# A recommendation tower on eight cores: the order of the gather loop's units, block 0's layer and the late weight loads

## The chip, the cores and the metric

The kernel runs on the 8 cores of one Trainium2 chip, each with 256 of the 2048 samples. The time is device microseconds of the slowest core. Engines: PE (TensorE), DVE (VectorE), ACT (ScalarE), POOL (GpSimd) and SP, whose queue only starts DMAs here.

## The reference

For each sample 26 embedding rows of 64 are looked up. Each row is projected to 128 (`Ws`) and layer-normed; the 26 fields are mixed to 32 (`Wsi`) and layer-normed over those 32; with the projected dense input that makes 33 vectors of 128. All their pairwise products (528) go through `Wl` and a third layer norm; then come three dense layers:

```python
y = layer_norm(jnp.einsum('bnd,ed->bne', sparse_t, Ws), gs, bs)
y = layer_norm(jnp.einsum('bne,pn->bep', y, Wsi), gsi, bsi)
T = jnp.concatenate([x[:, None, :], jnp.swapaxes(y, 1, 2)], axis=1)
Z = jnp.einsum('bnd,bmd->bnm', T, T)
out = layer_norm(Z[:, TRIL_I, TRIL_J] @ Wl.T, gl, bl)      # 384 of 512 kept
h = relu(concat([out, dense]) @ W_top1 + b1); h = relu(h @ W_top2 + b2); y = h @ W_top3
```

## The kernel before, in words

**Gathers.** The 256 x 26 rows of a core are 26 tiles of 128 row pairs; each tile takes two indirect DMAs (halves h = 0, 1), 52 in all, issued by POOL. Gather g waits until gather g-2 has landed (lines 382 to 393). Every tile has its own place in `rows`, so no gather ever waits for the arithmetic.

**Units.** The tiles are grouped in nine units: two tiles, then eight times three. A unit k passes through these steps, each a helper with a wait on a semaphore at its head. PE `turn_rows` (transposes, line 405), ACT `copy_et`, PE `times_gram` (413), DVE `times_rows`, `sum_rows`, `row_variance`, ACT `row_sd`, DVE `row_reciprocal`, `normalize_rows`: the norm of each row. PE `over_fields` (426, 434), ACT `u_high`, DVE `u_low`, PE `project` (446 to 455): the mixed fields, as a high and a low part. ACT `square`, DVE `sum_squares`, ACT `y_deviation`, DVE `normalize_y` (into `feat`): the second norm. PE `pairs` (469), ACT `copy_z`, PE `select` (484 to 490), ACT `z_high`, DVE `z_low`: the pair products as rows of `zt`. Most buffers between the steps are single: `p_t`, `p_q`, `p_u`, `p_y`, `p_z`, `p_s` in PSUM, `ut_high`, `ut_low`, `y_sq`, `prod` in SBUF.

**Order.** Each engine works off one list written by hand, and an instruction that waits holds all behind it. In the list of PE (lines 606 to 668) unit j's `turn_rows` runs one round ahead, `times_gram(j)` is followed by `over_fields(j-1)`, `select(j-3)`, `turn_rows(j+1)`, `project(j-1)`, `pairs(j-2)`: three units are under way at once. The first units stand outside the loop, with `fold_parts` and `fold_sum` (a correction of `wl` from the biases) and the products of `keep_clock`, whose result nobody reads.

**Layer.** When the units of a block of 128 samples are through (units 0 to 4 for block 0), `layer(n, part)` multiplies `zt` by `wl`: three parts of nine products into `p_b` (545). Block 0's three parts stand after the loop. `layer_variance`, `layer_deviation`, `normalize_layer` give `z_hat`, `turn_z_hat` turns it (553), `copy_hz` scales it; then `hidden_1` (558), `hidden_2` (569), `output` (577). `hidden_1` has a part over the dense input (chunks 3, 4) that needs only `w1`.

**Weights.** `wl` is loaded first thing; ACT and DVE split it into `wl_high` (721) and `wl_low` (982). SP loads `w1` and `w2` once the last gather has landed.

## Time and profile before

| | |
|---|---|
| median of 3 runs | 152.43 us (152.39 to 152.76) |
| profiled execution | 153.25 us, slowest core 6 with a span of 151.6 us |
| spans of the 8 cores | 146.9 to 151.6 us, mean granted clock of PE 0.830 to 0.886 |
| busy on core 6 | PE 105.7 us (70%), DVE 67.8, ACT 43.5, POOL 51.5 |
| gathers | 52, first issue at 4.85 us, last at 100.07 us; 2.5 us from issue to landing (median) |

The span runs from the first to the last instruction of a core; the profiled execution took 1.65 us more than that of core 6. A granted clock of 1.00 is 2.4 GHz, 0.50 is 1.2 GHz. Busy PE time counts a product as longer when the clock is lower.

### The profile page before, as it was taken

What the parts mean: (1) busy time and instruction counts of PE and PEld (TensorE: products, weight loads), DVE (VectorE), ACT (ScalarE), POOL (GpSimd) and SP (SyncE); (2) the same over time, 40 slices, a digit from 0 to 9 for tenths busy, and PEclk for the clock granted to TensorE, in tenths of its full rate; (3) what the DMA queues carried; (4) which work ended last, traced back from release to release, by engine and by line L of the source; (5) the groups of instructions that cost most, each with busy time, mean ns of one, the idle gap of its engine ahead of it and who ended that gap; (6) DMA issues with size and microseconds to landing.
All of it is one profiled execution on the core that took longest, in us unless ns stands there. A gap on an engine that the chain in (4) does not pass through costs nothing.

```text
span 151.6 us, 3578 instructions; the slowest of 8 cores (146.9 to 151.6 us)
## 1 busy us (share of the span) xinstructions
PE 105.7 (70%) x1327; PEld 78.8 (52%) x1327; DVE 67.8 (45%) x165; ACT 43.5 (29%) x108; POOL 51.5 (34%) x62
## 2 busy tenths in 40 slices
PE   0390699320899992915949309905999999999994
PEld 0280542110403772813848306804878778889992
DVE  0365068463010696780495802830598364104110
ACT  3020309340300252611425203301436221400622
POOL 3504426755655563745646265420000000000000
PEclk9998579995555699995599975895599999999999
DMA  2957521001111011010110100101920000000000
GB/s 28 227 181 221 178 54 25 18 17 26 22 17 22 20 23 22 17 22 17 25 24 17 22 17 17 29 2 25 375 99 4 0 4 0 4 0 2 0 4 0
DMA packets 4179, 6.93 MB, mean 46 GB/s; under 512 B 1281, under 2 KB 2178, under 8 KB 4162
## 3 DMA queue, kind: packets, MB, share of 16 engines
q1 hardware_dynamic: 2498, 5.00, 11.1%
q0 software_dynamic: 1664, 1.71, 6.1%
q8 instruction: 11, 0.18, 0.5%
q14 instruction: 6, 0.05, 0.1%
HBM read 6.70 MB, written 0.00 MB: 44 GB/s over the span
## 4 chain that ended last, share of the span: by engine, by line
DMA 49%; PE 28%; issue 16%; POOL 3%; DVE 1%; POOLq 0%; ACT 0%; SPq 0%; DVEq 0%; ACTq 0%
DMA rows<-in_table,index 48%; PE p_b L545 9%; PE p_y L558 3%; PE p_q L558 3%; POOL rows L390 3%; PE p_s L484 3%; PE p_z L469 2%; PE p_u L426 1%; DMA row_base<-in_row_base 1%; PE p_u L569 1%; PE p_q L413 1%; PE p_y L446 1%; PE p_q L569 1%; PE p_t L569 1%; PE p_t L405 1%
## 5 line engine op out<-in xcount | busy, mean ns | idle before, releaser
L390 POOL DMA_INDIRECT rows<-in_table,index x52 | 50.3, 968 | 48.6 <-DMA rows<-in_table,index 36.9
L405 PE MATMUL p_t<-early,rows 128*128 128x128 f32 x26 | 6.3, 366 | 36.7 <-DMA rows<-in_table,index 36.7
L405 PEld LDWEIGHTS p_t<-early,rows 128*128 128x128 f32 x26 | 3.8, 188 | 38.5 <-issue 38.5
L867 DVE TENSOR_REDUCE y_sum<-y_sq 128x15 f32<-128x480 f32 (+2 forms) x18 | 10.4, 622 | 11.6 <-ACT y_sq L693 11.4
L676 ACT COPY et<-p_t 128x384 f32<-128x384 f32 (+1 forms) x9 | 4.2, 468 | 37.3 <-PE p_t L405 37.3
L829 DVE TENSOR_TENSOR prod<-p_q,rows 128x384 f32<-128x384 f32 (+1 forms) x9 | 4.9, 539 | 18.2 <-PE p_q L413 18.2
L693 ACT ACTIVATE y_sq<-p_y 128x480 f32<-128x480 f32 (+2 forms) x18 | 8.9, 547 | 9.3 <-PE p_y L455 9.3
L413 PE MATMUL p_q<-gram,et 128*128 128x128 f32 x52 | 11.3, 373 | 0.2 <-ACT et L676 0.2
L413 PEld LDWEIGHTS p_q<-gram,et 128*128 128x128 f32 x52 | 9.3, 263 | 3.3 <-issue 3.0
L876 DVE TENSOR_TENSOR feat<-p_y,y_rs 128x480 f32<-128x480 f32 (+2 forms) x18 | 10.5, 627 | 0.9
L847 DVE RECIPROCAL rs_e<-sd_e 128x6 f32<-128x6 f32 (+1 forms) x9 | 1.7, 188 | 19.8 <-ACT sd_e L681 19.8
L484 PE MATMUL p_s<-zs,early 128*32 128x72 f32 (+9 forms) x288 | 10.1, 290 | 0.0
L687 ACT CAST ut_high<-p_u 128x480 fp32r<-128x480 f32 (+2 forms) x9 | 4.8, 537 | 16.6 <-PE p_u L434 16.6
L426 PE MATMUL p_u<-w_tile,rows_n 128*128 128x160 f32 x48 | 9.3, 332 | 0.3 <-DVE rows_n L853 0.3
L484 PEld LDWEIGHTS p_s<-zs,early 128*32 128x32 f32 x288 | 8.0, 124 | 1.1 <-issue 0.4
L469 PEld LDWEIGHTS p_z<-feat 128*32 128x32 f32 x544 | 6.6, 126 | 3.6 <-issue 3.6
L426 PEld LDWEIGHTS p_u<-w_tile,rows_n 128*128 128x128 f32 x48 | 8.2, 224 | 0.3 <-issue 0.3
L469 PE MATMUL p_z<-feat 128*32 128x34 f32 x544 | 7.7, 216 | 0.0
L583 PE MATMUL p_y<-early 128*128 128x512 f32 x10 | 6.1, 733 | 0.0
L861 DVE TENSOR_TENSOR ut_low<-p_u,ut_high 128x480 fp32r<-128x480 f32 (+2 forms) x9 | 5.6, 623 | 1.1 <-ACT ut_high L687 0.8
L446 PE MATMUL p_y<-bias_c,bias_w 64*128 64x480 f32 (+2 forms) x18 | 5.5, 588 | 0.0
L982 DVE SCALAR_TENSOR_TENSOR wl_low<-wl,pair_g,wl_high 128x512 fp32r<-128x512 f32 x8 | 5.5, 743 | 0.0
(153 smaller groups left out, 184.3 us busy)
## 6 DMA issues: line engine op xcount, KB each, us to landing
wl<-in_wl SPq DMA_DIRECT2D x3, 768.0 KB, 4.5
w<-in_w SPq DMA_DIRECT2D x2, 512.0 KB, 6.4
rows<-in_table,index POOLq DMA_INDIRECT x52, 2.5
w<-in_w SPq DMA_DIRECT2D x1, 768.0 KB, 5.0
early<-in_early SPq DMA_DIRECT2D x1, 269.5 KB, 3.2
dense<-in_dense SPq DMA_DIRECT2D x2, 128.0 KB, 3.9
later<-in_later SPq DMA_DIRECT2D x1, 229.5 KB, 5.3
ids<-in_ids SPq DMA_DIRECT2D x1, 26.0 KB, 1.8
```

The source lines that it names most:

```text
L390: pool.indirect_dma_start(out=rows[:, i, h, :], out_offset=None, in_=a["table"], in_offset=bass.IndirectOffsetOnAxis(ap=index[:, group, t, ...
L405: last = nc.tensor.transpose(p_t[:, 128 * m:128 * m + 128], rows[:, i].rearrange("r h d -> r (h d)"), eye)
L413: last = nc.tensor.matmul(p_q[:, 128 * m:128 * m + 128], et[:, k % 2, m, :], gram[:], start=True, stop=True)
L426: last = nc.tensor.matmul(p_u[:, at[m]:at[m] + NP * (WHOLE + fifth)], rows_n[:, i].rearrange("r h d -> r (h d)"), w.rearrange("r s p -> r ...
L446: nc.tensor.matmul(out, bias_w[of, :], bias_c[of].rearrange("r s c -> r (s c)")[:, 0:width], start=True, stop=False)
L469: last = nc.tensor.matmul(p_z[NP * s:NP * s + NP, SLOTS * g:SLOTS * g + SLOTS], f[:, 0:NP], f, start=True, stop=True)
L484: nc.tensor.matmul(out[NP * q:NP * q + NP, 0:chunks, groups * s:groups * s + count], eye[:, NP * s:NP * s + NP], zs[:, k % 2].rearrange("r ...
L545: last = nc.tensor.matmul(p_b[:], z[:, c, SB * n:SB * n + SB], w[:, c, :], start=part == 0 and c == 0, stop=part == 2 and c == KC - 1)
L558: last = nc.tensor.matmul(out, w1[:, c, 128 * m:128 * m + 128], hz[:, n, c, :] if c < 3 else dt_all[:, n, c - 3, :], start=start and c == ...
L693: nc.scalar.activation(y_sq[:, half * h:half * h + half].rearrange("e s p -> e (s p)"), p_y[:, 512 * h:512 * h + NP * half], ACT.Square).t ...
L867: nc.vector.tensor_reduce(y_sum[:, of], y_sq[:, of], AX, ALU.add).then_inc(y_summed, 1)
L876: nc.vector.tensor_tensor(feat[:, first:first + half, 0:NP], p_y[:, 512 * h:512 * h + NP * half].rearrange("e (s p) -> e s p", p=NP), y_rs ...
```

## The change

- Semaphores of the gathers: a ring of four instead of one per half and unit. Gather g still waits for gather g-2, and PE for the last two gathers of a unit.
- One loop over the units on each engine: in round j PE does `turn_rows(j)`, `times_gram(j)`, `pairs(j-1)`, `over_fields(j)`, `select(j-1)`, `project(j)`. `fold_sum` stands in round 1 and `keep_clock` is left twice ahead of the loop.
- Block 0's layer: parts 0 and 1 at the end of rounds 6 and 7, part 2 in round 8 behind `times_gram`; its statistics in round 8 of ACT and DVE.
- `wl_high` and `wl_low` are made two chunks a round in rounds 1 to 4.
- `w1` is loaded when units 2 and 3 have landed, `w2` after unit 4 (counting from 0).
- After the loop: the dense part of `hidden_1` of both blocks around `pairs(8)` and `select(8)`; `hidden_1(0)` ahead of `turn_z_hat(1)`, `hidden_2(0)` behind it; ACT does `relu_1(0)` before `layer_deviation(1)`.

```diff
@@ -66,6 +66,11 @@
 HALF = [sum(WHOLE + (TILES[i][1] > 0) for i in u) for u in UNITS]
 FIRST = [2 * sum(HALF[:u]) for u in range(LAST)]
 MAXH = max(HALF)
+
+RING = 4
+DEPTH = 2
+GATHERS = [(i, h) for u in UNITS for i in u for h in range(2)]
+ENDS = [2 * sum(SIZES[:u + 1]) for u in range(LAST)]
 MAXS = 2 * MAXH
 
 UNITS_OF = [next(u + 1 for u in range(LAST) if FIRST[u] + 2 * HALF[u] >= SB * (n + 1)) for n in range(NB)]
@@ -272,7 +277,7 @@
         wl_high_ready = sem("wl_high_ready")
         wl_low_ready = sem("wl_low_ready")
 
-        gathered = [[sem(f"gathered{h}_{k}") for k in range(LAST)] for h in range(2)]
+        gathered = [sem(f"gathered{r}") for r in range(RING)]
         et_put = sem("et_put")
         et_ready = sem("et_ready")
         q_done = sem("q_done")
@@ -331,6 +336,15 @@
             if count > 0:
                 eng.wait_ge(semaphore, count)
 
+        def after_gather(eng, g):
+
+            eng.wait_ge(gathered[g % RING], 16 * (g // RING + 1))
+
+        def after_rows(eng, k):
+
+            for g in range(ENDS[k] - DEPTH, ENDS[k]):
+                after_gather(eng, g)
+
         def columns_of_u(k):
 
             at, found = 0, []
@@ -357,10 +371,11 @@
                     sp.wait_ge(wl_in, 16 * (c // 3 - 1 + 1))
                 sp.dma_start(wl[:, c:c + 3], a["wl"][:, c:c + 3]).then_inc(wl_in, 16)
 
-            for h in range(2):
-                sp.wait_ge(gathered[h][LAST - 1], 16 * len(UNITS[LAST - 1]))
+            after_rows(sp, 2)
             sp.dma_start(w1[:, 0:3], a["w1"][0:USED].rearrange("(c p) m -> p c m", p=128)).then_inc(w1_in, 16)
+            after_rows(sp, 3)
             sp.dma_start(w1[:, 3:5], a["w1"][ML:ML + DD].rearrange("(c p) m -> p c m", p=128)).then_inc(w1_in, 16)
+            after_rows(sp, 4)
             sp.dma_start(w2[:], a["w2"].rearrange("(c p) m -> p c m", p=128)).then_inc(w2_in, 16)
 
             sp.wait_ge(out_ready, NB)
@@ -379,18 +394,14 @@
             nc.gpsimd.memset(feat[:, :, AT_ONE], 1.0).then_inc(set_by_pool, 1)
 
             pool.wait_ge(index_ready, 2)
-            for k in range(LAST):
-                for m, i in enumerate(UNITS[k]):
-                    group, t = TILES[i]
-                    for h in range(2):
-                        if m > 0:
-                            pool.wait_ge(gathered[h][k], 16 * m)
-                        elif k > 0:
-                            pool.wait_ge(gathered[h][k - 1], 16 * len(UNITS[k - 1]))
-                        pool.indirect_dma_start(
-                            out=rows[:, i, h, :], out_offset=None, in_=a["table"],
-                            in_offset=bass.IndirectOffsetOnAxis(ap=index[:, group, t, h:h + 1], axis=0),
-                        ).then_inc(gathered[h][k], 16)
+            for g, (i, h) in enumerate(GATHERS):
+                group, t = TILES[i]
+                if g >= DEPTH:
+                    after_gather(pool, g - DEPTH)
+                pool.indirect_dma_start(
+                    out=rows[:, i, h, :], out_offset=None, in_=a["table"],
+                    in_offset=bass.IndirectOffsetOnAxis(ap=index[:, group, t, h:h + 1], axis=0),
+                ).then_inc(gathered[g % RING], 16)
 
         POOL_SETS = 6
 
@@ -398,8 +409,7 @@
         def _(pe):
             def turn_rows(k):
 
-                for h in range(2):
-                    pe.wait_ge(gathered[h][k], 16 * len(UNITS[k]))
+                after_rows(pe, k)
                 after(pe, et_ready, k)
                 for m, i in enumerate(UNITS[k]):
                     last = nc.tensor.transpose(p_t[:, 128 * m:128 * m + 128],
@@ -560,6 +570,11 @@
                                             start=start and c == chunks[0], stop=stop and c == chunks[-1])
                 return last
 
+            def hidden_1_dense(n):
+                pe.wait_ge(w1_in, 32)
+                for m in (0, 2, 1, 3):
+                    hidden_1(n, m, (3, 4), h1_of[n][m], m == 0 or n == 1 and m == 1, False)
+
             def hidden_2(n):
                 pe.wait_ge(w2_in, 16)
                 pe.wait_ge(h1_act_ready, (4, 6)[n])
@@ -613,58 +628,43 @@
             over_fields(0)
             keep_clock(2)
             fold_parts()
-            turn_rows(1)
-            keep_clock(1)
-            times_gram(1)
-            turn_rows(2)
             pe.wait_ge(bias_chain, 9)
             project(0)
-            fold_sum()
-            for j in range(2, LAST):
+            for j in range(1, LAST):
+                turn_rows(j)
+                if j == 1:
+                    fold_sum()
                 times_gram(j)
-                over_fields(j - 1)
-                if j >= 3:
-                    select(j - 3)
-                if j + 1 < LAST:
-                    turn_rows(j + 1)
-                project(j - 1)
-                pairs(j - 2)
-
-            over_fields(LAST - 1)
-            select(LAST - 3)
-            layer(0, 0)
-            project(LAST - 1)
-            pairs(LAST - 2)
-            layer(0, 1)
-            select(LAST - 2)
-            layer(0, 2)
+                if j == LAST - 1:
+                    layer(0, 2)
+                pairs(j - 1)
+                over_fields(j)
+                select(j - 1)
+                project(j)
+                if j in (LAST - 3, LAST - 2):
+                    layer(0, j - LAST + 3)
+
+            turn_z_hat(0)
+            hidden_1_dense(0)
             pairs(LAST - 1)
-
-            pe.wait_ge(w1_in, 32)
-            hidden_1(1, 0, (3, 4), h1_of[1][0], True, False)
-            hidden_1(1, 2, (3, 4), h1_of[1][2], False, False)
+            hidden_1_dense(1)
             select(LAST - 1)
-            hidden_1(1, 1, (3, 4), h1_of[1][1], True, False)
-            hidden_1(1, 3, (3, 4), h1_of[1][3], False, False)
-            turn_z_hat(0)
             for part in range(3):
                 layer(1, part)
-
             pe.wait_ge(hz_act_ready, 3)
             for m in range(4):
-                if m == 3:
-                    turn_z_hat(1)
-                last = hidden_1(0, m, (3, 4, 0, 1, 2), h1_of[0][m], True, True)
+                last = hidden_1(0, m, (0, 1, 2), h1_of[0][m], False, m == 3)
             last.then_inc(h1_done, 1)
+            turn_z_hat(1)
+            hidden_2(0)
             pe.wait_ge(hz_act_ready, 5)
             pe.wait_ge(hz_dve_ready, 1)
             for at, m in enumerate((0, 2, 1, 3)):
                 last = hidden_1(1, m, (0, 1, 2), h1_of[1][m], False, at % 2 == 1)
                 if at % 2 == 1:
                     last.then_inc(h1_done, 1)
-            hidden_2(0)
+            output(0, out_of[0])
             hidden_2(1)
-            output(0, out_of[0])
             output(1, out_of[1])
 
         @block.scalar
@@ -773,49 +773,40 @@
             place_x(1)
             row_sd(0)
             u_high(0)
-            weights_high(range(0, RAMP))
             copy_parts()
-            copy_et(1)
-            weights_high(range(RAMP, LIN))
-            row_sd(1)
-            copy_et(2)
-            for j in range(2, LAST + 1):
-                square(j - 2, 0)
-                square(j - 2, 1)
-                if j >= 3:
-                    copy_z(j - 3)
-                y_deviation(j - 2)
-                if j == 3:
+            square(0, 0)
+            square(0, 1)
+            y_deviation(0)
+            for j in range(1, LAST):
+                copy_et(j)
+                if j <= LIN // 2:
+                    weights_high((2 * j - 2, 2 * j - 1))
+                if j == LIN // 2 + 1:
                     weights_high((LIN,))
-                u_high(j - 1)
-                if j >= 3:
-                    z_high(j - 3)
-                if j + 1 < LAST:
-                    copy_et(j + 1)
-                if j < LAST:
-                    row_sd(j)
-
-            square(LAST - 1, 0)
-            square(LAST - 1, 1)
-            copy_z(LAST - 2)
-            y_deviation(LAST - 1)
-            z_high(LAST - 2)
+                row_sd(j)
+                copy_z(j - 1)
+                u_high(j)
+                z_high(j - 1)
+                if j == LAST - 1:
+                    layer_deviation(0)
+                square(j, 0)
+                square(j, 1)
+                y_deviation(j)
+
+            copy_hz(0)
             copy_z(LAST - 1)
-            layer_deviation(0)
             z_high(LAST - 1)
-            copy_hz(0)
-
-            layer_deviation(1)
-            copy_hz(1)
             act.wait_ge(h1_done, 1)
             for m in range(4):
                 relu_1(0, m)
+            layer_deviation(1)
+            copy_hz(1)
+            relu_2(0)
             act.wait_ge(h1_done, 2)
             for m in (0, 2):
                 relu_1(1, m)
-            relu_2(0)
+            put_out(0)
             relu_2(1)
-            put_out(0)
             put_out(1)
 
         @block.vector
@@ -1017,39 +1008,30 @@
             normalize_rows(0)
             bias_rows()
             u_low(0)
-            weights_low(range(0, RAMP))
-            times_rows(1)
-            sum_rows(1)
-            row_variance(1)
-            weights_low(range(RAMP, LIN))
-            row_reciprocal(1)
-            normalize_rows(1)
-            for j in range(2, LAST + 1):
-                sum_squares(j - 2, 0)
-                sum_squares(j - 2, 1)
-                if j < LAST:
-                    times_rows(j)
-                normalize_y(j - 2)
-                if j < LAST:
-                    sum_rows(j)
-                u_low(j - 1)
-                if j < LAST:
-                    row_variance(j)
+            for j in range(1, LAST):
+                sum_squares(j - 1, 0)
+                sum_squares(j - 1, 1)
+                normalize_y(j - 1)
+                times_rows(j)
+                sum_rows(j)
+                row_variance(j)
                 if j == 2:
                     add_linear()
-                if j == 4:
+                row_reciprocal(j)
+                normalize_rows(j)
+                if j == LAST - 1:
+                    layer_variance(0)
+                u_low(j)
+                z_low(j - 1)
+                if j == LAST - 1:
+                    normalize_layer(0)
+                if j <= LIN // 2:
+                    weights_low((2 * j - 2, 2 * j - 1))
+                if j == LIN // 2 + 1:
                     weights_low((LIN,))
-                if j >= 3:
-                    z_low(j - 3)
-                if j < LAST:
-                    row_reciprocal(j)
-                    normalize_rows(j)
             sum_squares(LAST - 1, 0)
             sum_squares(LAST - 1, 1)
             normalize_y(LAST - 1)
-            z_low(LAST - 2)
-            layer_variance(0)
-            normalize_layer(0)
             z_low(LAST - 1)
             layer_variance(1)
             normalize_layer(1)
```

## Rows read from the trace of the kernel before

All rows are of core 6, the profiled core, but for group 4. Times are us; a timeline row gives start, duration, engine, line, operation, operands, count and, in brackets, the idle time ahead of it and what ended it.

**Rows 1.** The page's part 4: the chain that ended last, by engine.
```profile
DMA 49%; PE 28%; issue 16%; POOL 3%; DVE 1%; POOLq 0%; ACT 0%; SPq 0%; DVEq 0%; ACTq 0%
```

**Rows 2.** Timeline of PE, 28 to 49 us.
```profile
28.84 0.52 PE L405 MATMUL p_t<-early,rows 128*128 128x128 f32 x3 [2.63 <-DMA rows<-in_table,index]
...
30.18 0.91 PE L413 MATMUL p_q<-gram,et 128*128 128x128 f32 x6
...
38.58 0.87 PE L405 MATMUL p_t<-early,rows 128*128 128x128 f32 x3 [7.49 <-DMA rows<-in_table,index]
...
40.64 1.91 PE L530 MATMUL p_b<-wl,fold_x 32*32 32x512 f32 x2
...
48.01 1.65 PE L413 MATMUL p_q<-gram,et 128*128 128x128 f32 x6
```

**Rows 3.** The chain in order of time, 103 to 138 us: start, us, what.
```profile
104.02 0.88 PE p_t L405 x3
...
107.85 1.58 PE p_q L413 x6
...
114.36 1.05 PE p_u L426 x6
...
116.72 2.29 PE p_b L545 x9
119.01 0.42 PE p_y L446 x2
...
120.08 0.70 PE p_z L469 x54
...
130.81 6.30 PE p_b L545 x27
```

**Rows 4.** Windows of core 1: length, PE, PEld, DVE, ACT, POOL; clock, DMA share, GB/s.
```profile
73.30:76.70 3.40, 2.17 (x40) 1.40 (x40) 2.75 (x7) 1.44 (x4) 2.00 (x2) 1.00 0.10 19
76.70:83.40 6.70, 5.83 (x78) 5.14 (x78) 1.74 (x3) 1.18 (x3) 4.09 (x5) 0.50 0.11 22
```

**Rows 5.** Windows of core 6, the same columns.
```profile
59.80:65.40 5.60, 5.30 (x125) 4.47 (x125) 3.74 (x8) 2.89 (x8) 3.38 (x4) 1.00 0.10 20
98.40:104.00 5.60, 0.00 (x0) 0.01 (x1) 1.57 (x5) 0.37 (x1) 0.94 (x1) 0.90 0.08 10
104.00:109.60 5.60, 5.58 (x83) 4.46 (x84) 1.96 (x4) 2.33 (x6) 0.00 (x0) 0.50 0.72 244
```

**Rows 6.** Timeline of all engines, 112 to 118 us.
```profile
112.91 0.48 PE L455 MATMUL p_y<-ut_low,wy_high 64*128 64x480 f32 x2
112.94 0.21 ACT L681 ACTIVATE sd_e<-var_g 128x6 f32<-128x6 f32 x1 [0.35 <-DVE var_g L842]
...
113.52 1.03 ACT L693 ACTIVATE y_sq<-p_y 128x480 f32<-128x480 f32 x2 [0.37 <-PE p_y L455]
...
116.36 1.22 DVE L876 TENSOR_TENSOR feat<-p_y,y_rs 128x480 f32<-128x480 f32 x2
...
116.86 0.39 ACT L712 CAST zt_high<-p_s 128x270 fp32r<-128x270 f32 x1 [0.55 <-PE p_s L490]
```

**Rows 7.** Timeline of DVE, 24 to 34 us.
```profile
24.94 3.39 DVE L982 SCALAR_TENSOR_TENSOR wl_low<-wl,pair_g,wl_high 128x512 fp32r<-128x512 f32 x5
...
31.26 0.56 DVE L829 TENSOR_TENSOR prod<-p_q,rows 128x384 f32<-128x384 f32 x1 [2.93 <-PE p_q L413]
...
32.58 0.17 DVE L842 TENSOR_SCALAR var_g<-var_e 128x6 f32<-128x6 f32 x1
```

**Rows 8.** The chain in order of time, 10 to 34 us: two landings of gathers.
```profile
16.66 4.05 DMA rows<-in_table,index
...
31.28 2.43 DMA rows<-in_table,index
```

**Rows 9.** Timeline of DVE and ACT, 138 to 143 us.
```profile
139.32 0.68 DVE L996 TENSOR_SCALAR z_hat<-p_b,l_mv,l_rs 128x384 f32<-128x384 f32 x1
...
142.00 1.14 ACT L753 ACTIVATE h<-p_q,later 128x128 f32<-128x128 f32 x4 [0.31 <-PE p_q L558]
```

## The prediction

> **What bounds the kernel now.** I read the chain that ended last first: half of it is DMA and only 28% PE [rows 1]. Up to 104 us it is a string of gather landings, each a wait of POOL for gather g-2; behind it stand 47.6 us of almost unbroken PE work (104.0 to the span's end at 151.6). Next the timeline of PE: after the first units it sits idle until a unit lands, then works off a burst. Units 2 and 8 start at 38.58 and 104.02 [rows 2, 3], six units in 65.4 us, so a unit lands every 10.9 us. Third, the granted clock, because these bursts do not all run at one speed: PE was idle for 5.6 us ahead of 104 and then ran 5.6 us at 1.2 GHz, while the burst from 59.8 ran at 2.4 GHz throughout [rows 5]. Core 1 shows a fall without any idle stretch: PE busy 2.17 of 3.40 us in short pieces, and the 6.7 us behind it were granted 0.50 [rows 4].
>
> So two questions decide: how much PE work leaves the tail, and whether the new order still keeps pace with a unit each 10.9 us. The old order has three units under way at once, so that waits of one are filled with another. The new one has hardly that.
>
> **The tail.** From the chain, PE's work behind the last landing that the change moves ahead of it: project(6) and pairs(5), from 104.90 to 107.85, 2.95 us; over_fields(7), select(5), project(7), pairs(6) from 109.43 to 114.36, 4.93; select(6), half of the 2.36 us between 114.36 and 116.72, 1.12; layer(0,0) and layer(0,1), 2.29 each [rows 3]. Together 13.6 us. If PE comes out of layer(0,1) at the higher clock, turn_rows and times_gram, 0.88 and 1.58 us here, take 0.52 and 0.91 [rows 2, 3]: 1.0 more. New waits come in, since less work lies between dependent steps:
> - between turn_rows(8) and times_gram(8) for ACT's copy: 0.7, filled by project(6) before;
> - turn_z_hat(0): z_hat is made behind u_low(8) and z_low(7). Counted from the start of over_fields(8), z_high(7) ends after 2.36 + 0.19 + 0.39, the deviation, reciprocal and z_hat (0.68) bring it to some 4.5, while project(8) ends after 3.43 [rows 3, 6, 9]: 1.1;
> - pairs(8): 4.2 us after project(8) (below), of which turn_z_hat and the dense products fill all but 1.1;
> - layer(1,0) behind z_high(8): 0.39 and the hand-overs, 0.75 [rows 6];
> - turn_z_hat(1): z_hat(1) was ready 2.9 us after the layer (137.11 to 140.00) [rows 3, 9]. ACT now does relu_1(0) first, 1.14 us [rows 9], and that waits for hidden_1(0): 2.7 us of wait, where 3.4 us of products hid it;
> - hidden_2 and output: 0.3.
>
> Sum 6.7. The new tail from the start of unit 8 is 47.6 - 13.6 - 1.0 + 6.7 = 39.7 us.
>
> **The pace of a unit.** A round is now a chain, because PE's list is in order and turn_rows(j+1) stands behind project(j). Three links, at the higher clock:
> - *second norm of the unit before*: last product of project ends 113.39, `feat` is complete at 117.58 [rows 6]: 4.2 us. DVE does this before times_rows(j), and it outlasts turn_rows, copy and times_gram (0.52 + 0.7 + 0.91, and ACT's copy waits behind y_deviation);
> - *row norm*: prod 31.26 to the end of var_g 32.75 [rows 7], then sd 112.94 to the first product of over_fields 114.36 [rows 6, 3], with a hand-over: 3.0 us, in which pairs(j-1) fits;
> - *over_fields, select, project*: 2.36 + 1.07 (119.01 to 120.08) = 3.43 [rows 3].
>
> That is 10.65 us when PE is late, and 8.75 when it waits for a landing (1.25 + 0.91 + 0.2 in place of 4.2). Two wl_low chunks a round, 0.68 us each [rows 7], stand ahead of the next sum_squares; part fits behind z_low, 0.65 delays it: 11.3 us in rounds 2 to 5. All of these against landings each 10.9.
>
> PE is late from the start: fold_sum, 40.64 to 48.01 or 7.37 us at the lower clock [rows 2], now stands between turn_rows(1) and times_gram(1). No row shows it at the higher clock; bounds are 3.7 (half) and 7.37. Core 6 was at the higher level at 28.84 and stays busy, so I take 3.7. Sum, everything at the higher clock: 28.84 + 0.4 + 3.7 + 0.9 + 0.2 + 3.0 + 3.4 = 40.4 for the end of round 1, against unit 2's landing at 38.5. Rounds 2 to 5: 4 x 11.3 = 45.2, 85.6. Round 6: 10.65, and 2.3 for layer(0,0): 98.6. Round 7: 8.75 (the layer covers the norm) and 2.3 for layer(0,1): 109.6. Unit 8 then starts 5.6 us later than before, and the span is 109.6 + 39.7 = **149.3 us**, 2.3 less than 151.6.
>
> **The clock is what remains.** In each late round PE has two waits of some 2 us (until `feat`, and for rows_n) around 0.7 us of pairs; core 1 shows that such pieces cost the clock [rows 4]. Then over_fields, select and part of project run at 1.2 GHz. Its price: project and pairs took 2.95 us there against 1.07 + 0.70 here, a factor 1.67 [rows 3]. On 3.43 us that is between 0 and 2.3 a round. The clock came back after some 5.6 us of full work [rows 5], so I take 1.75: over_fields and select in full, a small part of project. In rounds 2 to 5 0.65 of it is already counted (wl_low then fits in). 1.0 in round 1 (select(0) is small), 4 x 1.1, 1.75 in round 6, 1.0 in round 7 behind the layer: 8.2 us. Span 157.5, execution 159.15. The profiled execution (153.25) stood 0.8 above the median of the runs, so I compare with 152.43: **158.3 us**, slower by 3.9%.
>
> The Trainium skill, "TensorE: Matmul & The Clock Gate", Part 1, speaks against this step: "For modeling, the ramp penalty is <1% of a typical kernel span". By it the 8.2 us would be at most 1.5, an estimate from that sentence and the span, and the result near no change. That is the second case below.
>
> **Parts that cost nothing here.** The ring of semaphores keeps the same g-2 rule; POOL's issues and gaps stay. The `w1` and `w2` loads (1.8 MB) now run beside gathers: a landing took 4.05 us beside the wl loads and 2.43 without [rows 8], so 0 to 1.6 us each, at most 4.8 in all. What hides it is PE's lateness of 2 to 6 us; without that it would be paid. They free nothing: before, they were issued at the last landing and first used behind the whole of block 0's layer. In SP's list only the output store stands behind their waits. The dropped keep_clock(1) lies beside a wait.
>
> **Rivals.**
> 1. *The clock holds*, chain as summed: 149.3 + 1.65 - 0.8 = 150.2, **faster**. Decides if the low-clock extra is under 0.3 us a round (2.3 us over seven rounds). For: the idle 5.6 us ahead of 104 were still granted 0.90 in the mean, so the level doesn't fall at once [rows 5]. Against: core 1's pieces [rows 4]. Chance 0.11; between it and the forecast, within 0.3% of before, 0.06.
> 2. *The gathers stay the bound*, because the engines overlap more than I see: unit 8 starts at 104.0 plus 0 to 4.8 for the loads, 104.0 + 39.7 + 0.85 = 144.6 to 149.4. Against: project(j) stands ahead of turn_rows(j+1) in one list. Chance 0.05.
> 3. *Slower still on one core*: fold_sum at the low clock (3.7 more) and the whole 2.3 in each round (3 to 4 more): 162 to 166. Core 1 was already down to 0.50 in places where core 6 was not, and the slowest of eight counts. Chance 0.18.
> 4. *Forecast*: 0.60, 153 to 162.
>
> What a measurement of this kernel can tell from no change is about 0.3%, 0.46 us. Faster: cases 1 and 2, 0.16. Same 0.06. Slower 0.78. The range leaves out the faster cases and reaches into the third: 151.9 to 166. Slower alone: 153 to 166.
>
> **What would show it.** PE's waits for gathers all but gone, and in their place waits of over_fields for rows_n and of pairs for `feat`, some 2 us each per unit; turn_rows(8) at 115 to 120 rather than 104; rounds of 11 to 13 us; the clock at 0.50 at over_fields in most rounds. The tail of 40 us is right if turn_rows(8) to the end takes 38.5 to 41.5, with a wait of 2.7 us ahead of turn_z_hat(1). The forecast is wrong if PE still waits for DMA in rounds 3 to 8, or if the granted clock in 40 to 110 us is near 1.

## The result, and the profile after

The changed kernel takes 171.81 us (median of 10 runs), the kernel before 152.6 us: a ratio of 1.110 (95% interval 1.104 to 1.116), so 11% slower, where 3.9% was forecast. In many runs here the four cores of one die take longer than the others whatever the kernel; a ratio with an interval is meant to leave such runs out, and where there were too few others a kernel's median over all its runs stands beside that of the kernel before from the same measurement, with the spans of the cores. In the four shortest of the runs, from which this ratio comes, the slowest core ended at 166.6 to 168.9 us, 5.6 to 9.4 us after the fastest.

The profiled execution took 171.52 us. Its cores (span, mean granted clock):

```profile
core 0: 164.7 us, clock 0.824
...
core 2: 170.0 us, clock 0.779
...
core 6: 161.2 us, clock 0.809
core 7: 160.3 us, clock 0.808
```

Cores 5 to 7 lie within 1 us of each other at some 161 us, the slowest, core 2, ends 9 us later. I read core 6 first, since the forecast was worked out from it. PE's starts of units (core 6; `turn_rows` is line 415 now):

```profile
29.55 0.52 PE L415 MATMUL p_t<-early,rows 128*128 128x128 f32 x3 [1.27 <-DMA rows<-in_table,index]
...
41.86 0.90 PE L415 MATMUL p_t<-early,rows 128*128 128x128 f32 x3
...
53.96 0.55 PE L415 MATMUL p_t<-early,rows 128*128 128x128 f32 x3
...
91.69 0.55 PE L415 MATMUL p_t<-early,rows 128*128 128x128 f32 x3
...
106.95 0.49 PE L415 MATMUL p_t<-early,rows 128*128 128x128 f32 x3
...
120.07 0.49 PE L415 MATMUL p_t<-early,rows 128*128 128x128 f32 x3
```

From unit 2 on no row has a wait for a gather in brackets. In the kernel before eight of the nine units had one, all but unit 3; [rows 2] shows those of units 1 and 2. Unit 8 starts at 120.07 instead of 104.02. One round of core 6, all engines, a few of its rows:

```profile
53.65 0.38 PE L465 MATMUL p_y<-ut_low,wy_high 64*128 64x480 f32 x2
...
54.18 1.03 ACT L693 ACTIVATE y_sq<-p_y 128x480 f32<-128x480 f32 x2 [0.99 <-PE p_y L465]
...
56.27 0.32 ACT L699 ACTIVATE y_sd<-y_sum,eps_col 128x30 f32<-128x30 f32 x1 [1.06 <-DVE y_sum L858]
56.50 0.46 ACT L676 COPY et<-p_t 128x384 f32<-128x384 f32 x1
...
57.14 1.22 DVE L867 TENSOR_TENSOR feat<-p_y,y_rs 128x480 f32<-128x480 f32 x2
57.21 1.62 PE L423 MATMUL p_q<-gram,et 128*128 128x128 f32 x6 [2.70 <-ACT et L676]
...
59.00 0.56 DVE L820 TENSOR_TENSOR prod<-p_q,rows 128x384 f32<-128x384 f32 x1 [0.64 <-PE p_q L423]
...
62.01 1.94 PE L436 MATMUL p_u<-w_tile,rows_n 128*128 128x160 f32 x6 [2.11 <-DVE rows_n L844]
...
66.75 0.45 PE L465 MATMUL p_y<-ut_low,wy_high 64*128 64x480 f32 x2
```

This is the chain, link by link: project of unit 2 ends at 54.0; ACT's copy stands behind y_deviation and starts at 56.50; times_gram, slower at this clock (1.62 us, 0.91 in round 8), ends after `feat` (58.36), so prod waits 0.64 for it; the row norm is 3.0 us; over_fields (1.94 for the products that took 1.05 in [rows 3]), select and project need 5.2 us, where they took 3.43. Two waits of PE, 2.70 and 2.11 us, stand between, with one stretch of products too short to fill them. The clock of these rounds (length; busy PE, PEld, DVE, ACT, POOL; clock, DMA, GB/s):

```profile
42.00:54.00 12.00, 7.59 (x126) 6.26 (x126) 7.03 (x15) 4.38 (x10) 5.66 (x6) 0.67 0.36 111
54.00:67.10 13.10, 8.29 (x127) 6.95 (x125) 7.41 (x15) 4.43 (x10) 5.66 (x6) 0.61 0.22 58
67.10:80.00 12.90, 8.27 (x127) 6.88 (x125) 7.25 (x16) 4.40 (x10) 7.53 (x8) 0.62 0.10 20
80.00:91.70 11.70, 7.28 (x120) 6.08 (x118) 6.56 (x15) 3.78 (x9) 6.41 (x7) 0.68 0.11 21
...
107.00:120.00 13.00, 9.70 (x135) 7.88 (x134) 5.91 (x12) 3.43 (x9) 0.00 (x0) 0.74 0.01 3
120.10:161.20 41.10, 31.11 (x388) 26.74 (x386) 12.50 (x28) 9.76 (x29) 0.00 (x0) 1.00 0.01 1
```

In the tail the chain shows the wait that was expected ahead of the second turn_z_hat (start, us, what):

```profile
138.29 6.54 PE p_b L555 x27
144.83 2.69 PE p_q L568 x24
...
148.75 0.19 ACT l_sd L744
...
149.30 0.69 DVE z_hat L987
...
150.13 0.30 PE p_b L563
```

hidden_1(0) ends at 147.5, PE goes on at 150.13; l_sd stands behind relu_1(0). The tail is 161.2 - 120.1 = 41.1 us, on cores 0 to 2 and 5 to 7 alike, and 42.7 and 42.8 on the other two.

The slowest core loses first in round 1. PE on core 2:

```profile
29.95 0.52 PE L415 MATMUL p_t<-early,rows 128*128 128x128 f32 x3 [1.60 <-DMA rows<-in_table,index]
30.40 1.04 PE L540 MATMUL p_b<-wl,fold_x 32*32 32x512 f32 x2
31.37 1.71 PE L538 MATMUL p_b<-parts,merge_b 128*32 128x512 f32 x2
33.01 1.91 PE L540 MATMUL p_b<-wl,fold_x 32*32 32x512 f32 x2
34.85 1.92 PE L538 MATMUL p_b<-parts,merge_b 128*32 128x512 f32 x2
...
45.78 0.55 PE L415 MATMUL p_t<-early,rows 128*128 128x128 f32 x3
```

fold_sum falls to the lower clock after its first quarter here (1.04 us for a quarter, then 1.91), and round 1 takes 15.8 us against 12.3 on core 6. So it does on cores 2, 3 and 4 (15.2 to 16.0); the other five need 11.8 to 12.4. The same is to be seen in the kernel with fewer pairs (below), on cores 2, 5 and 6. Rounds 2 to 5 then average 13.6 us on core 2 and 12.5 on core 6. The lower clock is the smaller part of that: PE is busy for 33.2 us in these four rounds on core 2 and for 31.4 on core 6, and the other 2.7 us are waits. In one of these rounds ACT starts late on what PE has written:

```profile
59.01 0.38 PE L465 MATMUL p_y<-ut_low,wy_high 64*128 64x480 f32 x2
...
60.44 1.04 ACT L693 ACTIVATE y_sq<-p_y 128x480 f32<-128x480 f32 x2
```

That is 1.04 us from the end of project to the squares. On cores 4 to 7 of this execution no unit has more than 0.16; on each of cores 0 to 3 two to four units have 0.3 to 1.6.

### The profile page after: what moved, and what is told of

It reads as the page before. It is cut to its first block, busy times and chain, and to the rows that moved or that the text cites. A ratio compares the mean times of both kernels' runs of the same rounds, so it can differ in the third digit from the quotient of the medians.

```text
span 170.0 us, 3585 instructions; the slowest of 8 cores (160.3 to 170.0 us)
## 1 busy us (share of the span) xinstructions
PE 113.5 (67%) x1325; PEld 87.3 (51%) x1325; DVE 70.7 (42%) x165; ACT 43.7 (26%) x108; POOL 51.7 (30%) x62
## 3 DMA queue, kind: packets, MB, share of 16 engines
q1 hardware_dynamic: 2498, 5.00, 10.7%
## 4 chain that ended last, share of the span: by engine, by line
PE 46%; DVE 15%; issue 14%; DMA 12%; ACT 8%; another core or an unknown queue 2%; POOL 2%; DVEq 1%; ACTq 0%; SPq 0%; POOLq 0%
DMA rows<-in_table,index 11%; PE p_u L436 8%; PE p_b L555 7%; PE p_q L423 6%; PE p_s L494 5%; DVE y_sum L858 4%; PE p_y L568 3%; DVE rows_n L844 2%; PE p_b L538 2%; PE p_y L456 2%; ACT y_sq L693 2%; DVE prod L820 2%; DVE var_e L827 2%; ACT et L676 2%; PE p_b L540 2%
## 5 line engine op out<-in xcount | busy, mean ns | idle before, releaser
L423 PE MATMUL p_q<-gram,et 128*128 128x128 f32 x52 | 12.7, 407 | 18.1 <-ACT et L676 18.1
L436 PE MATMUL p_u<-w_tile,rows_n 128*128 128x160 f32 x48 | 14.2, 458 | 13.8 <-DVE rows_n L844 11.5
L423 PEld LDWEIGHTS p_q<-gram,et 128*128 128x128 f32 x52 | 10.5, 293 | 21.6 <-issue 21.6
L436 PEld LDWEIGHTS p_u<-w_tile,rows_n 128*128 128x128 f32 x48 | 11.3, 297 | 14.6 <-issue 14.6
L858 DVE TENSOR_REDUCE y_sum<-y_sq 128x15 f32<-128x480 f32 (+2 forms) x18 | 10.4, 620 | 6.9 <-ACT y_sq L693 6.9
L820 DVE TENSOR_TENSOR prod<-p_q,rows 128x384 f32<-128x384 f32 (+1 forms) x9 | 4.9, 543 | 17.4 <-PE p_q L423 16.7
L479 PE MATMUL p_z<-feat 128*32 128x34 f32 x544 | 9.8, 228 | 2.4 <-DVE feat L867 1.2
L479 PEld LDWEIGHTS p_z<-feat 128*32 128x32 f32 x544 | 8.1, 136 | 5.1 <-issue 5.1
L494 PE MATMUL p_s<-zs,early 128*32 128x72 f32 (+9 forms) x288 | 10.2, 293 | 0.0
L415 PE MATMUL p_t<-early,rows 128*128 128x128 f32 x26 | 4.9, 296 | 7.8 <-DMA rows<-in_table,index 7.8
L681 ACT ACTIVATE sd_e<-var_g 128x6 f32<-128x6 f32 (+1 forms) x9 | 1.9, 208 | 29.5 <-DVE var_g L833 27.1
L415 PEld LDWEIGHTS p_t<-early,rows 128*128 128x128 f32 x26 | 2.9, 145 | 10.2 <-issue 10.0
L965 DVE TENSOR_TENSOR zt_low<-p_s,zt_high 128x270 fp32r<-128x270 f32 (+2 forms) x9 | 3.8, 425 | 10.1 <-ACT zt_high L712 10.1
L712 ACT CAST zt_high<-p_s 128x270 fp32r<-128x270 f32 (+2 forms) x9 | 3.4, 374 | 10.2 <-PE p_s L500 7.4
```

Source lines behind the costliest of these rows:

```text
L415: last = nc.tensor.transpose(p_t[:, 128 * m:128 * m + 128], rows[:, i].rearrange("r h d -> r (h d)"), eye)
L423: last = nc.tensor.matmul(p_q[:, 128 * m:128 * m + 128], et[:, k % 2, m, :], gram[:], start=True, stop=True)
L436: last = nc.tensor.matmul(p_u[:, at[m]:at[m] + NP * (WHOLE + fifth)], rows_n[:, i].rearrange("r h d -> r (h d)"), w.rearrange("r s p -> r ...
L479: last = nc.tensor.matmul(p_z[NP * s:NP * s + NP, SLOTS * g:SLOTS * g + SLOTS], f[:, 0:NP], f, start=True, stop=True)
L494: nc.tensor.matmul(out[NP * q:NP * q + NP, 0:chunks, groups * s:groups * s + count], eye[:, NP * s:NP * s + NP], zs[:, k % 2].rearrange("r ...
L820: nc.vector.tensor_tensor(prod[:, 0:m].rearrange("r g d -> r (g d)"), p_q[:, 0:D * m], rows[:, tiles[0]:tiles[-1] + 1].rearrange("r t h d ...
```

## The experiments

The theory: a round is one string of dependent steps on three engines; PE is late from round 1 on; the clock falls in its waits. The rivals: the early loads, the clock alone, and later the place of the layer, fold_sum, and something particular to the slowest cores.

**The loads alone, in the kernel before.**

`after_unit(k)`, not shown, waits for both halves of unit k.

```diff
-            for h in range(2):
-                sp.wait_ge(gathered[h][LAST - 1], 16 * len(UNITS[LAST - 1]))
...
+            after_unit(2)
             sp.dma_start(w1[:, 0:3], ...)
+            after_unit(3)
             sp.dma_start(w1[:, 3:5], ...)
+            after_unit(4)
             sp.dma_start(w2[:], ...)
```

> The kernel before with only the early loads of w1 and w2 (after units 2, 3 and 4). Theory (the chain of a unit is what costs; the loads are hidden by PE's lateness): here the gathers are the bound, so the loads show: 0 to 4.8 us longer, I expect 1.5 (ratio 1.00 to 1.03). Rival (the loads beside the gathers cause the loss of the changed kernel, 17 us): ratio 1.05 or more.

Ratio 1.025 (1.012 to 1.039): 3.9 us, inside the bounds of 0 to 4.8 but more than twice my 1.5. Where the gathers are the bound, 1.8 MB beside them cost nearly the whole upper bound. That is a quarter of the changed kernel's loss at most.

**The changed kernel with late loads.**

```diff
-            after_rows(sp, 2)
+            after_rows(sp, LAST - 1)
...
-            after_rows(sp, 3)
...
-            after_rows(sp, 4)
```

> The changed kernel with w1 and w2 loaded when the last gather has landed, as before. Theory: PE was late by far more than the loads cost, so the time stays within 1% of the changed kernel's (ratio to before 1.10 to 1.12). Rival (the loads disturb the slowest cores): ratio 1.06 or less.

Median 170.71 us beside 153.65, a quotient of 1.11. Unit 8 starts at 118.4 to 126.5 us, as late as with early loads (119.2 to 128.9). In the changed kernel the loads are hidden, and the rival falls.

**Products in PE's waits.** `fill(bank, n)` issues n products of 128x128 whose result nobody reads.

```diff
+                if 2 <= j < LAST - 1:
+                    fill(p_z, 5)
                 times_gram(j)
...
                 pairs(j - 1)
+                if 2 <= j < LAST - 1:
+                    fill(p_u, 6)
                 over_fields(j)
```

> The changed kernel with products whose result nobody reads in PE's two waits of rounds 2 to 7: 5 of 128x128 between turn_rows and times_gram, 6 between pairs and over_fields. Theory (about half of the excess is the lower clock at times_gram, over_fields, select and project, some 2 to 3 us a round): clock of the loop near 1, rounds of 10.7 to 11.5 us, ratio to before 1.02 to 1.06. Rival (the chain costs the same at either clock): ratio 1.10 or more, as the products only add work.

Median 172.87 us beside 153.65: no gain in the time, which is the rival's number, though its reason falls with the rounds below. The cores part: cores 0 to 3 end at 155.6 to 157.0 with a clock of 0.93 to 0.95, cores 4 to 7 at 163.7 to 172.4. On cores 0 to 3 eleven of the sixteen rounds 2 to 5 took 10.7 to 11.3 us, five 11.5 to 12.1; round 1, which got no products, took 15.6 to 16.1.

**The same with products in round 1 as well.**

```diff
+                if j == 1:
+                    pe.wait_ge(x_placed, NB)
+                    fill(p_z, 6)
                 turn_rows(j)
...
-                if 2 <= j < LAST - 1:
+                if j < LAST - 1:
                     fill(p_u, 6)
```

> changed_fill with 6 products ahead of turn_rows(1) and 6 behind pairs(0) as well. Theory (the sum at the higher clock throughout was right but for the tail): round 1 takes 12 us instead of 16, rounds 2 to 5 10.7 to 11, cores without gaps end at 151 to 153 us. Rival: round 1 stays at 15 to 16.

Round 1 takes 11.7 to 11.8 us on cores 0 to 3, and they end at 150.8 to 153.3. Their rounds 2 to 5 take 10.4 to 12.4 us, 11.4 in the mean; on cores 1 to 3 PE waits for a gather again in three or four of the rounds, 1.8 to 2.6 us in all. Windows of core 1, unit 2 to unit 8 and the tail:

```profile
41.00:110.00 69.00, 55.79 (x892) 48.60 (x891) 41.80 (x84) 24.69 (x57) 32.86 (x34) 0.95 0.17 45
110.50:153.00 42.50, 32.83 (x388) 28.41 (x386) 12.48 (x28) 9.97 (x29) 0.00 (x0) 0.96 0.01 1
```

So the clock's share of the changed kernel is 161 - 152 = 9 us, if its cores 5 to 7 are set beside cores 0 to 3 here, and what is left is close to the chain at 2.4 GHz. The time itself, 174.16 us beside 155.24, is set by cores 4 to 7 (170.2 to 172.0). One of these four ended last in every run of both filled kernels, so what the products do to the whole program without such cores is not shown. On cores 4 to 7 pairs comes in pieces; PE on core 7:

```profile
60.00 1.20 PE L479 MATMUL p_z<-feat 128*32 128x34 f32 x42 [0.60 <-DVE feat L878]
61.63 0.36 PE L479 MATMUL p_z<-feat 128*32 128x34 f32 x4 [0.43 <-issue]
62.43 0.30 PE L479 MATMUL p_z<-feat 128*32 128x34 f32 x3 [0.44 <-issue]
63.20 0.35 PE L479 MATMUL p_z<-feat 128*32 128x34 f32 x5 [0.47 <-issue]
63.97 0.34 PE L479 MATMUL p_z<-feat 128*32 128x34 f32 x5 [0.42 <-issue]
64.74 0.35 PE L479 MATMUL p_z<-feat 128*32 128x34 f32 x5 [0.43 <-issue]
```

64 products take 5.1 us instead of 1.1, in pieces that start 0.77 to 0.80 us apart, with nothing in the records that PE waited for ("issue"). And the engines behind PE start late: the last project product of that round ends at 72.2, ACT's squares start at 74.51; on core 1 it is 63.70 and 63.84.

**Without fold_sum.**

```diff
-                for g in range(KQ):
-                    of = slice(NP * g, NP * g + NP)
-                    ...
+                last = nc.tensor.matmul(p_b[:, 0:128], eye, early[:, 0:128], start=True, stop=True)
                 last.then_inc(fold_done, 1)
```

> The changed kernel without the four groups of products of fold_sum (one product of 128x128 in their place; wl_lin then holds other numbers). Theory (PE is late from round 1 on, so every us there reaches the end): 4 us less on cores that ran it at the higher clock, 7 on the slowest, ratio to before 1.06 to 1.08. Rival (the lateness comes from the later rounds alone and round 1 has slack): ratio 1.10 or more.

Ratio 1.096 (1.083 to 1.108), 2 us less than with it, not 4 to 7: between the theory and its rival. Round 1 now takes 9.7 to 10.9 us, some 2.4 us less than on a core that ran fold_sum at the higher clock and 6 less than on the others. The gathers aren't what stops it there: only core 6 waits for one at unit 2, 0.56 us. Part of the gain is lost again in round 2, 13.1 us on core 0 where the changed kernel's core 6 takes 12.1. The cores end at 159.1 to 164.4, closer together than in the profiled execution with fold_sum (160.3 to 170.0); in its four shortest runs the slowest core ends 5.3 to 8.3 us after the fastest, against 5.6 to 9.4. So fold_sum matters most for the cores on which round 1 takes 16 us, and it is not the whole of what sets them apart.

**The layer behind round 8's times_gram.**

```diff
-                    layer(0, 2)
+                    for part in range(3):
+                        layer(0, part)
...
-                if j in (LAST - 3, LAST - 2):
-                    layer(0, j - LAST + 3)
```

> The changed kernel with all three parts of block 0's layer in round 8 behind times_gram(8). Theory: rounds 6 and 7 lose 2.3 us of products each but the second norm, which these covered, comes into the open (1.9 each), so unit 8 starts 0.8 us earlier at most, and the tail grows by 4.2 us: 3.4 us slower, ratio to before 1.12 to 1.14. Rival (the layer inside the loop is part of what makes PE late): faster than the changed kernel by 2 us or more.

Ratio 1.164 (1.151 to 1.177), though its two shortest runs, 174.01 and 175.84 us, are only some 1.14 times the median of the kernel before, 153.92. Core against core it is 6.5 us slower than the changed kernel (core 7 ends at 166.9 instead of 160.3), twice what I expected, and the rival falls. On core 7 round 6 is 2.2 us shorter, but the tail takes 49.9 us instead of 41.1. 4.6 us of that are products. The second norm of unit 7 is no longer covered, so times_gram(8) waits 2.57 us for its copy instead of 0.88; and the tail starts at the lower clock (the layer's first part took 3.61 us, 2.36 in the loop). Against having all of it in the tail, taking the layer into the loop was a gain.

**ACT's copy first.**

```diff
             for j in range(1, LAST):
                 copy_et(j)
+                square(j - 1, 0)
+                square(j - 1, 1)
+                y_deviation(j - 1)
...
-                square(j, 0)
-                square(j, 1)
-                y_deviation(j)
```

> The changed kernel with ACT's copy_et(j) ahead of the squares of unit j-1. Theory (the copy stands 2 us behind y_deviation, and at the lower clock times_gram then ends after feat): rounds 0.6 us shorter, 4 to 5 us in all, ratio to before 1.07 to 1.09 on the same kind of core. Rival (DVE's feat ends last, the copy is hidden): no change, ratio 1.10 to 1.12.

Median 179.1 us beside 153.92, a quotient of 1.164: slower than the changed kernel, not 4 us faster, and slower than the rival's no change. Core 6 ends at 172.0, 10.8 us later. One of its rounds:

```profile
54.81 0.38 PE L465 MATMUL p_y<-ut_low,wy_high 64*128 64x480 f32 x2
...
55.82 0.48 ACT L676 COPY et<-p_t 128x384 f32<-128x384 f32 x1 [1.16 <-PE p_t L415]
56.19 1.04 ACT L693 ACTIVATE y_sq<-p_y 128x480 f32<-128x480 f32 x2
56.55 0.91 PE L423 MATMUL p_q<-gram,et 128*128 128x128 f32 x6 [0.88 <-ACT et L676]
...
59.05 1.22 DVE L867 TENSOR_TENSOR feat<-p_y,y_rs 128x480 f32<-128x480 f32 x2
60.18 0.55 DVE L820 TENSOR_TENSOR prod<-p_q,rows 128x384 f32<-128x384 f32 x1
```

times_gram ends at 57.5 and prod starts at 60.2: it waits for `feat`. The squares start 1.0 us after project instead of 0.15, and rounds 2 to 5 are 0.5 us longer in the mean. The larger part of the loss lies where a layer stands ahead of turn_rows, as the copy, and with it the squares, now wait for that layer: 2.3 us in rounds 6 and 7, and 6.1 us in the tail, which takes 47.2. There `feat` of unit 7 is complete 5.1 us after turn_rows(8) starts, 1.9 in the changed kernel, PE waits 1.8 us for rows_n instead of 0.4, and over_fields runs at the lower clock (1.94 us instead of 1.05). I had put the 0.64 us on the wrong link: the second norm is the longer of two strings, and what delays it lengthens the round.

**Two units' norms interleaved.** project moves into the next round, and DVE works on the row norm of j between the steps of the second norm of j-1.

```diff
             for j in range(1, LAST):
                 turn_rows(j)
+                project(j - 1)
+                times_gram(j)
...
+                if j >= 2:
+                    select(j - 2)
+                if j >= LAST - 2:
+                    layer(0, j - LAST + 2)
+                over_fields(j)
                 pairs(j - 1)
-                over_fields(j)
-                select(j - 1)
-                project(j)
...
```

> The loop with a lag of one and a half: project(j-1) between turn_rows(j) and times_gram(j), select(j-2) and block 0's layer before over_fields(j), pairs(j-1) behind it, and the row norm and the second norm of two units interleaved on ACT and DVE. Theory (the two norms in one string are what makes a round 12 to 13 us): rounds of 9 to 10 us where PE isn't waiting for gathers, so the gathers are the bound again, unit 8 starts at 101 to 107 us, the tail takes 41 to 43, ratio to before 0.95 to 1.00. Rival (any closer lag makes PE late, whatever the order): ratio 1.06 or more.

Median 162.82 us beside 153.92. Against the changed kernel that is 9 us faster, against the one before 9 slower, between the theory and its rival. Rounds 2 to 7 take 9.1 to 12.8 us but for one of 13.7, and 10.2 to 12.1 in each core's mean, where core 6 of the changed kernel has 13.0; I had expected 9 to 10. Unit 8 starts at 103.4 to 112.3 us, on three of the eight cores within the 101 to 107 that I had given. So the two norms in one string were part of what makes a round long. The tail took 48 to 50 us, not 41 to 43: two parts of the layer, select(6) and project(7) are back in it.

**The short lag in the last round alone, in the kernel before.** turn_rows(8) waits until project(6), pairs(5) and two parts of the layer are done.

```diff
-                if j + 1 < LAST:
+                if j + 1 < LAST - 1:
                     turn_rows(j + 1)
                 project(j - 1)
                 pairs(j - 2)
+                if j + 1 == LAST - 1:
+                    layer(0, 0)
+                    layer(0, 1)
+                    turn_rows(j + 1)
...
-            layer(0, 0)
             project(LAST - 1)
             pairs(LAST - 2)
-            layer(0, 1)
+            layer(0, 2)
...
-            layer(0, 2)
```

> The kernel before, with project(6), pairs(5) and parts 0 and 1 of block 0's layer ahead of turn_rows(8), in PE's wait for the last gathers. Theory (the tail is what the change shortens rightly; it needs the short lag in the last round alone, since the lag of the other rounds keeps the gathers the bound): unit 8 starts by 1 us later at most on cores that wait for gathers, the tail is 7.5 us shorter and starts at the higher clock, ratio to before 0.95 to 0.97. Rival (PE is as good as late before already, what is put ahead only moves turn_rows(8)): ratio 0.99 to 1.01.

> The kernel before with only parts 0 and 1 of block 0's layer ahead of turn_rows(8). Theory: 4.6 us off the tail and unit 8 starts no later on cores that wait 5 us for gathers: ratio 0.96 to 0.98, some 2 us behind before_drain_first. Rival as there: 0.99 to 1.01.

before_layer_first has only the two parts of the layer ahead. The medians are 157.69 and 156.47 us beside 155.09, quotients of 1.017 and 1.009 (ratios 1.041, 1.021 to 1.061, and 1.030, 1.016 to 1.045). And yet six of the first's eight cores end at 145.9 to 148.6, a seventh at 149.7; core 5 ends at 157.4. That core ended last in every run of both kernels, and in ten of the eleven runs of the kernel before in this measurement too (150.2 to 155.2). On core 0, PE no longer stops ahead of unit 8, and unit 8 starts at the higher clock:

```profile
92.00:104.70 12.70, 12.57 (x204) 9.90 (x205) 5.42 (x12) 3.18 (x8) 4.67 (x5) 0.87 0.14 23
104.70:110.00 5.30, 4.00 (x55) 3.32 (x53) 3.65 (x8) 2.66 (x7) 0.00 (x0) 1.00 0.98 329
```

The tail is 42.3 us on all eight cores. Core 5 had its pairs in pieces from 55 to 89 us, 16 waits of 7.1 us in all, and its select too (7 waits, 2.8 us). Neither of my two cases allowed for different answers on different cores. I ran it once more:

> before_drain_first once more. Theory: seven or eight cores at 142 to 149 us; where the kernel before has a core with gaps, this one has it too and ends 2 to 4 us later there (ratio 1.00 to 1.04), where it has none the ratio is 0.96 to 0.98. Rival: the slow core is the kernel's own: ratio 1.03 or more again.

Median 158.29 us beside 155.24. Five cores ended at 144.8 to 148.3, one at 149.4, cores 5 and 7 at 153.8 and 154.6. Core 7 ended last in all of its runs, and in nine of the eleven of the kernel before. In both measurements the median of cores 0 to 3 is some 2 us lower than in the kernel before (144 to 147 us beside 146 to 149), that of cores 4 to 7 some 2 us higher (149 to 152 beside 147 to 151). So it is not a version that beats the kernel before.

**A quarter of pairs.** These kernels leave out three quarters of the products of pairs (p_z keeps old numbers there).

```diff
-                    for s in range(SQ):
+                    for s in range(1):
```

> The changed kernel with a quarter of the products of pairs (those of s = 0; the rest of p_z keeps old numbers). Theory (on the slowest core PE's instructions of pairs come with gaps that nothing in the records explains, and a serial chain passes each on to the end): the cores that had no gaps change by under 2 us, as pairs lies in the wait for rows_n there, the slowest comes to within 3 us of them, ratio to before 1.05 to 1.08. Rival (the slow cores lose it at the lower clock or in DVE and ACT): the spread of 5 to 10 us stays, ratio 1.10 or more.

> The kernel before with a quarter of the products of pairs, as a control. Theory: its waits for gathers hide the gaps for the most part, so it gains less than the changed kernel: 0.5 us a unit in the tail (2 us) and up to 2 us on its slowest core, ratio 0.97 to 0.99. Rival: it gains as much as the changed kernel, ratio under 0.96.

> before_drain_first with a quarter of the products of pairs. Theory (its slowest core is slow by gaps in pairs alone): all cores end at 141 to 147 us, ratio to before 0.94 to 0.97. Rival: one core stays at 153 or more, ratio 1.00 or more.

The last has all eight cores at 144.0 to 146.2 and a ratio of 0.967 (0.960 to 0.975), as its theory said. That ratio holds the gain of fewer pairs as well: the kernel before with the same pairs has 152.16 us beside 153.93, near what was expected, and against it 148.94 is 2% less. Nor does it show that fewer pairs took a slow core away, as in this measurement the kernel before had no core that ended last in most of its runs. For the changed kernel the theory fell: 171.02 us beside 153.93, and the spread stays, 161.1 to 168.4. Three cores have a round 1 of 16.2 to 17.4 us, among them the two latest, 2 and 5; but core 1, with 12.5, ends at 165.0 too. So I took both away:

> The changed kernel without the products of fold_sum and with a quarter of those of pairs. Theory (these two are what sets the slowest core apart): cores within 3 us of each other, 157 to 160 us, ratio to before 1.04 to 1.06. Rival (the clock's turn at other places does it): a spread of 5 us or more, ratio 1.07 or more.

Ratio 1.065 (1.051 to 1.080). Cores end at 157.5 to 163.2, a spread of 5.7 us (4.6 and 5.0 in the two shortest runs), where the theory asked for 3. Against the 5.6 to 9.4 us of the changed kernel the two explain a part of what sets the slowest core apart. What is left are rounds 4 or 5 of 13.6 to 14.2 us on cores 4, 6 and 7 where others have 11.7 to 13.0. In these no pairs come in pieces, but ACT's squares start late, on core 7 1.58 us behind project.

## Why the prediction was wrong in size

- **The tail.** 39.7 us forecast, 41.1 measured, with the wait of 2.7 us ahead of turn_z_hat(1) at 2.6. Right within 1.4 us on six cores, 3.1 on the other two; the waits for z_high, `feat` and z_hat(0) came out at 0.9, 1.3 and 1.0.
- **The chain of a round.** Right at the higher clock: changed_fill_all has 11.4 us in rounds 2 to 5 on cores 0 to 3 (forecast 11.3), 12.0 to 13.4 in round 6 (12.95), 11.0 in round 7 (11.05), and these cores ended at 150.8 to 153.3 where the sum said 149.3; the rest is the tail. At the lower clock a link changes that the sum left alone: times_gram ends after `feat`, 0.64 us.
- **PE late from the start.** Right on core 6: unit 2 started at 41.86, forecast 40.4 and 1.0 for the clock. Waits for gathers went from eight of PE's units to two.
- **The clock, 8.2 us.** Right in size: 9 us by changed_fill_all. Core 6: rounds 2 to 5 took 49.8 us, forecast 49.6 (4 x 11.3 and 4 x 1.1). So close a hit is partly luck, as the four took 12.1, 13.2, 12.9 and 11.6 us, and only one chunk of weights falls into round 5, where the sum had two. Rounds 6 and 7 took 28.4, forecast 26.8: in round 7 over_fields still ran at the lower clock, though the sum gave that round back most of the price. The span of core 6 was forecast as 157.5 and measured as 161.2. The first rival, in which the clock holds, did not happen: it stood at 0.61 to 0.68 in rounds 2 to 5. The Trainium skill, "TensorE: Matmul & The Clock Gate", Part 1, has the sentence "the ramp penalty is <1% of a typical kernel span" where it speaks of the warm-up at a kernel's start. The prediction set it against a level that falls again in each round, and there it is no bound: 9 us of 161 is 5.6%.
- **The loads.** Hidden, as forecast; their price without cover, 3.9 us, lay in the bounds.
- **The step that failed** is the passage from this sum, which is one of core 6, to the time of the slowest of eight cores. The forecast put nothing there. A ratio of 1.110 is 169.4 us, 11 above the forecast of 158.3: 3.7 us are core 6 itself, the rest is the way to the slowest core. In the profiled execution that way is 8.8 us. 3.5 of them are round 1: I took 3.7 us for fold_sum because core 6 was at 2.4 GHz there, and there it took 3.9, but on three of eight cores it fell to 1.2 GHz after a quarter, and took 6.3 us on core 2. 4.5 are rounds 2 to 5, of which PE's longer products are 1.8 and waits 2.7; I had taken 1.75 us a round for the clock on every core, and no wait that one core has and another has not. The third rival, at a chance of 0.18, had this step: its 3.7 and 3 to 4 us come to 7 to 8 beside the 8.8. Its 162 to 166 us fell short because core 6 was 3.7 us over the forecast too, and it put down to the clock what is in the main waits. With eight cores some core was to be expected there. That the waits for gathers of the kernel before, 2 to 6 us a unit, had hidden such differences is argued and not shown: its profiled cores lay within 4.7 us, and in other executions of it within 3.1 to 12.7, those of the changed kernel within 5.6 to 11.7.
- **Open.** What makes PE's products come in pieces on some cores, and why ACT starts late on PE's results there, by up to 1.6 us in the changed kernel and 3.3 in changed_fill_all. The two don't need each other: the slowest core of the changed kernel has the late starts with most of its pairs in one piece. In the kernels with a quarter of pairs no pieces of pairs are left to speak of, and the late starts are. Both are found mostly on the cores of one die, and one core of that die can end last in nearly every run, of the kernel before as well, so the chip may have as large a part in it as the order of the units. Nothing here shows the cause, and the remaining 5.7 us of spread without fold_sum and most of pairs is open too.

## What to carry to other kernels

A short lag between steps turns three queues into one string of dependent steps; before shortening it, add up that string and compare it with the interval at which data lands, at both clock levels. Here it cost 11% as a change of every round, and in the last round alone it gained some 2 us on four cores and lost as much on the other four. A sum read from one core is a forecast for that core: give the slowest of eight a term of its own, from what differs between the cores in the trace of before.

## What the runs showed of the hardware that I had not expected

- In rounds in which PE waited up to 2.7 us ahead of times_gram and up to 2.1 ahead of over_fields, its granted clock was 0.61 to 0.68 in the mean and over_fields ran at 1.2 GHz (1.94 us instead of 1.05). Products of no use in these waits held it at 0.95 on four cores and made rounds of 12 to 13 us into 11 to 12.
- With these products in place, the four cores of one die ended at 151 to 153 us and the four of the other at 170 to 172, in one execution of the same program.
- 1.8 MB in three loads beside the gathers cost the kernel before 3.9 us, 1.3 us a load, where a gather took 2.5 us from issue to landing.
- ACT's squares started 0.15 us after PE's last product in most units of every run. In the round shown of core 7 it was 2.3 us, behind a stretch in which PE's products came in pieces, and on core 2 of the changed kernel 1.04 us without such a stretch.
